# Attention and dense layers of a graph layer in one program, with the ELU of three chunks inside attention

## The edit

Attention and the dense layers are one program with one memory layout, so that the weights of the dense layers, their high and low parts and the first chunk's transposes are done before attention ends. The ELU of the first three chunks is done in attention, one tile of 128 rows for every two heads of the following chunk: VectorE fills empty rows with one operation and takes the reciprocal (`fix`), GpSimd divides (`quotient`), VectorE takes the minimum with zero (`divide`), ScalarE the exponential (`exp`), VectorE the rest (`elu`). The last chunk's four tiles are done by VectorE and ScalarE between the layers of the first chunk, and VectorE divides them. The residual `x` is loaded straight into `x2` and is no longer read and rewritten by GpSimd: the bias of layer 4 is a matmul ahead of its products. ScalarE writes the high part of a hidden layer before its full copy, and TensorE waits for the parts one at a time. Five experts' weights are split between the chunks, and the choice of the two experts for three chunks stands at the end in one piece instead of three. The experts' program is the same but for one wait.

```diff
+            def quotient(eng, t):
+                eng.wait_ge(rden_s, t + 1)
+                eng.tensor_tensor(by_head(spare(t // TC)[:, t % TC, :]), num[:, t, :, 0:D],
+                                  rden[:].unsqueeze(2).broadcast_to([P, H, D]), ALU.mult).then_inc(h_out, 1)
 ...
                 def _(pool):
 ...
                         pool.tensor_tensor(mine, own[:, :, 0, :], own[:, :, 1, :], ALU.add).then_inc(head_done, 1)
+                        if c and h % 2 == 0:
+                            quotient(pool, (c - 1) * TC + h // 2)
 ...
                 def _(act):
+                    def exp(t, tile):
+                        act.wait_ge(min_s, t + 1)
+                        act.activation(tile, tile, ACT.Exp).then_inc(exp_s, 1)
 ...
+                        c, at = divmod(n - 2, H)
+                        if c >= 1 and at % 2 == 0:
+                            exp((c - 1) * TC + at // 2, e_sb[:])
 ...
                 def _(dve):
 ...
-                        dve.tensor_tensor(gap[:], colsum[:], empty[:, i, :].unsqueeze(2).broadcast_to([P, H, DX]), ALU.mult).then_inc(gap_s, 1)
-                        dve.wait_ge(gap_s, c * TC + i + 1)
-                        dve.tensor_tensor(mine, mine, gap[:], ALU.add).then_inc(fixed, 1)
 ...
+                    def fix(t):
+                        dve.wait_ge(flag_s, 2 * (t // TC + 1))
+                        dve.scalar_tensor_tensor(num[:, t], colsum[:], empty[:, t % TC:t % TC + 1], num[:, t], ALU.mult, ALU.add).then_inc(fixed, 1)
+                        dve.wait_ge(fixed, t + 1)
+                        if t:
+                            dve.wait_ge(h_out, t)
+                        dve.reciprocal(rden[:], num[:, t, :, D]).then_inc(rden_s, 1)
+
+                    def divide(t, low):
+                        mine = spare(t // TC)[:, t % TC, :]
+                        if t >= NT - TC:
+                            quotient(dve, t)
+                        dve.wait_ge(h_out, t + 1)
+                        if t and t < NT - TC:
+                            dve.wait_ge(enc_s, t)
+                        dve.tensor_scalar(low, mine, 0.0, None, ALU.min).then_inc(min_s, 1)
+
+                    def elu(t, low):
+                        mine = spare(t // TC)[:, t % TC, :]
+                        dve.wait_ge(exp_s, t + 1)
+                        dve.scalar_tensor_tensor(mine, low, -1.0, mine, ALU.add, ALU.max).then_inc(enc_s, 1)
 ...
                     for n in range(HEADS):
+                        c, h = divmod(n, H)
+                        earlier = (c - 1) * TC + h // 2
                         convert(n)
                         if n + 1 < HEADS:
 ...
                             masks(NHALF * (n + 1))
                             masks(NHALF * (n + 1) + 1)
+                        else:
+                            elu(earlier, e_sb[:])
+                            cut_weights()
+                            enc_lo(0)
                         collect(n)
-                        mean_where_empty(n)
+                        if c and h == 0:
+                            flags(c - 1)
+                        if c and h % 2 == 0:
+                            fix(earlier)
+                        if c and h % 2 and n + 1 < HEADS:
+                            elu(earlier, e_sb[:])
                         if n + 1 < HEADS:
                             masks(NHALF * (n + 1) + 2)
                             masks(NHALF * (n + 1) + 3)
+                        if c and h % 2 == 0:
+                            divide(earlier, e_sb[:])
 ...
+                    flags(NC - 1)
+                    last_divide(0)
+                    last_divide(1)
+                    for c in range(NC + 1):
+                        if c < NC:
+                            hidden_lo(c, 0, 0)
+                        if c:
+                            norm(c - 1)
+                        if c < NC:
+                            hidden_lo(c, 1, 1)
+                        if c:
+                            norm_lo(c - 1)
+                        if c == 0:
+                            last_elu(0)
+                            last_elu(1)
+                            last_divide(2)
+                        if c < NC:
+                            hidden_lo(c, 2, 0)
 ...
+                        if c + 1 < NC:
+                            enc_lo(c + 1)
+                        if c < NC:
+                            layer_out(c)
+                        if 1 <= c < NC:
+                            early_lo(c - 1)
 ...
                 def _(pe):
 ...
+                            if n == HEADS - 1 and at == NHALF - 1:
+                                turn_enc(0)
 ...
+                    for c in range(NC + 1):
+                        if c < NC:
+                            layer1(c)
+                        if c:
+                            turn_norm(c - 1)
+                        if c < NC:
+                            layer2(c)
+                        if c:
+                            gate(c - 1)
+                        if c < NC:
+                            layer3(c)
+                        if c:
+                            turn_scores(c - 1)
+                        if c + 1 < NC:
+                            turn_enc(c + 1)
+                        if c < NC:
+                            layer4(c)
```

More of the change, by code:

```diff
@@ L119, in layer_kernel @@
+        xn = (xn_a, xn_b)
+        xt_hi, xt_lo = zip(xt0, xt1, xt2, xt3)
         rows = spare_adj[0:2 * H, 0:N]
-        wh_ring = spare_adj.rearrange("p (r c) -> p r c", c=F)
+        wh_ring = spare_adj[:].rearrange("p (r c) -> p r c", c=F)
         WR = 4
[L124 to L133, removed]
@@ L134, in layer_kernel @@
-        uv = sb(attention, "uv", [P, NT, H, 2, PARTS, DX], BF16)
-        xn = (xn_a, xn_b)
-        with ExitStack() as st:
[L137 to L156, removed]
@@ new lines, in layer_kernel, with weight @@
+        layers = [("w2", w2, F1, F2), ("w3", w3, F2, F3), ("gate", gate_w, F, E), ("w4", w4, F3, F), ("w1", w1, F, F1)]
+        cut, raw = {}, {}
+        def weight(stack, name):
+            k, m_ = {n: (k_, w_) for n, s_, k_, w_ in layers}[name]
+            with ExitStack() as lent:
+                pad(lent, k // P * m_ * 4)
+                raw[name] = sb(lent, name + "_raw", [P, k // P, m_])
+            cut[name] = (sb(stack, name + "_hi", [P, k // P, m_], F32R), sb(stack, name + "_lo", [P, k // P, m_], F32R))
@@ new lines, in layer_kernel @@
+        num_kept = ExitStack()
+        num = sb(num_kept, "num", [P, NT, H, DX], side="right")
+        with ExitStack() as lay:
+            pad(lay, H * P * 2)
+            pad(lay, NT * H * 2 * 4)
+            pad(lay, UV)
+            sg = sb(lay, "sg", [P, RH, GH, JG, CH], F8)
+            pad(lay, N * 2)
+            e_sb = sb(lay, "e_sb", [P, F])
+            pad(lay, NT * H * 4)
+            weight(lay, "w1")
+            with ExitStack() as lent:
+                b4_raw = sb(lent, "b4_raw", [96, F])
+                b4_rest = sb(lent, "b4_rest", [96, F])
+            weight(lay, "w4")
+            adj8_1 = sb(lay, "adj8_1", [P, NT, CH], U8)
+            m1 = sb(lay, "m1", [P, RH, GH, JG, CH], F8)
+            weight(lay, "w2")
+            weight(lay, "w3")
+            weight(lay, "gate")
+            sums = sb(lay, "sums", [P, 2, TC, 2, DX])
+            b4_rows = sb(lay, "b4_rows", [96, F], BF16)
+            b1_sb, b2_sb, b3_sb = sb(lay, "b1_sb", [P, F1 // P]), sb(lay, "b2_sb", [P, F2 // P]), sb(lay, "b3_sb", [P, F3 // P])
+            rden = sb(lay, "rden", [P, H])
+            most = sb(lay, "most", [P, TC])
+            empty = sb(lay, "empty", [P, TC])
@@ new lines, in layer_kernel @@
+        adj8 = (adj8_0, adj8_1)
+        with ExitStack() as lay:
+            pad(lay, P * 2)
+            scores = sb(lay, "scores", [P, NT, E])
+            sel = sb(lay, "sel", [P, NT, E])
+            prefix_sb = sb(lay, "prefix_sb", [P, 2, P], BF16)
+            gb_sb = sb(lay, "gb_sb", [P, E])
+            tri = sb(lay, "tri", [P, E * E])
+            stats2 = sb(lay, "stats2", [P, TC, 6])
+            mv2 = sb(lay, "mv2", [P, TC, 2])
+            rstd2 = sb(lay, "rstd2", [P, 2 * TC])[:, 0:TC]
+            half2 = sb(lay, "half2", [P, 2 * TC])[:, 0:TC]
+            eps2 = sb(lay, "eps2", [P, 2 * TC])[:, 0:TC]
+            pad(lay, H * P * 2 + NT * H * 2 * 4 - P * 2 - 2 * NT * E * 4 - 2 * P * 2 - E * 4 - E * E * 4 - TC * 32 - 3 * TC * 8)
+            x2 = sb(lay, "x2", [P, NT, F])
+            with ExitStack() as lent:
+                ew_raw = sb(lent, "ew_raw", [P, E, KF, F])
+            ew_lo = sb(lay, "ew_lo", [P, E, KF, F], F32R)
+            with ExitStack() as lent:
+                pad(lent, XC)
+                e3_sb = sb(lent, "e3_sb", [P, TC, F])
+                pad(lent, XC)
+                pad(lent, 2 * XC)
+                et_hi = sb(lent, "et_hi", [P, KF, CH], F32R)
+                et_lo = sb(lent, "et_lo", [P, KF, CH], F32R)
```

(151 more changed lines are left out.)

632 lines of the change are left out of this document (234 added, 398 removed).

## The program it belongs to

```python
Wh = einsum('nf,hfd->hnd', x, W)
e = leaky_relu(e_src[:, :, None] + e_dst[:, None, :], 0.2)
att = softmax(where(adj > 0, e, -9e15))
h = elu(einsum('hnm,hmd->hnd', att, Wh))
enc = transpose(h, (1, 0, 2)).reshape(2048, 512)
out = relu(enc @ W1.T + b1)      # 512 -> 256
out = relu(out @ W2.T + b2)      # -> 128
out = relu(out @ W3.T + b3)      # -> 256
x = x + out @ W4.T + b4          # -> 512
# then: x = x + mix of two experts of layernorm(x), chosen by a gate
```

## The kernel as it stood

| | before |
|---|---|
| median of 3 runs | 836.21 us (836.08 to 838.32) |
| profiled execution | 836.25 us, span 834.4 us |
| TensorE busy | 687.1 us (82%) |
| VectorE busy | 621.1 us (74%) |
| ScalarE busy | 467.3 us (56%) |
| GpSimd busy | 239.1 us (29%) |

### Its profile

One profiled execution on the slowest core, in us unless ns is written; L12 is line 12 of the kernel. 1 busy time (PEld: TensorE's weight loads), 2 busy tenths in 40 slices (PEclk: granted clock), 3 DMA queues, 4 the chain that ended last, 5 costly groups with the idle time before them and its releaser, 6 DMA issues. The chain is left out here.

```text
span 834.4 us, 14809 instructions
## 1 busy us (share of the span) xinstructions
PE 687.1 (82%) x5649; PEld 602.2 (72%) x5650; DVE 621.1 (74%) x915; ACT 467.3 (56%) x749; POOL 239.1 (29%) x193
## 2 busy tenths in 40 slices
PE   4999859999999999999999725777864699999600
PEld 3677529999999999999999723655642488888500
DVE  6587978888899889988988595897879834343454
ACT  4654879888888888888888133545363011112000
POOL 1700001122222221122222295542040423232375
PEclk9899959999999999999999957999975599999955
DMA  9120011111011111100000088141113255555497
GB/s 312 59 74 26 0 51 51 53 52 52 29 50 52 52 52 52 52 26 2 2 2 2 3 294 326 50 153 51 50 51 105 64 169 159 170 158 169 147 298 250
DMA packets 37994, 78.66 MB, mean 94 GB/s; under 512 B 4592, under 2 KB 5872, under 8 KB 37904
## 3 DMA queue, kind: packets, MB, share of 16 engines
q1 hardware_dynamic: 32256, 59.24, 20.1%
q0 software_dynamic: 5680, 18.62, 8.7%
HBM read 59.23 MB, written 20.45 MB: 95 GB/s over the span
## 5 line engine op out<-in xcount | busy, mean ns | idle before, releaser
L600 ACT ACTIVATE sg<-p_s,d_bias 128x512 fp8e4<-128x512 f32 x512 | 299.0, 747 | 49.4 <-PE p_s L679 49.4
L698 PE MATMUL p_acc<-uv,sg 128*128 128x195 bf16 x2048 | 258.0, 248 | 2.8 <-DVE sg L613 2.8
L704 PE MATMUL p_acc<-uv,m 128*128 128x195 bf16 x2048 | 257.9, 248 | 0.0
L698 PEld LDWEIGHTS p_acc<-uv,sg 128*128 128x128 fp8e4 x2048 | 181.2, 98 | 7.5 <-DVE sg L613 3.7
L704 PEld LDWEIGHTS p_acc<-uv,m 128*128 128x128 fp8e4 x2048 | 180.5, 98 | 0.5 <-DVE m L618 0.3
L584 POOL TENSOR_TENSOR sums<-sums,scale 128x520 f32<-128x520 f32 x32 | 44.5, 1389 | 354.2 <-DVE sums L629 354.2
L618 DVE TENSOR_TENSOR m<-sg,adj 128x512 uint32<-128x512 uint32 x128 | 102.6, 801 | 4.4
L613 DVE SCALAR_TENSOR_TENSOR sg<-sg,adj 128x512 uint32<-128x512 uint32 x128 | 100.1, 782 | 7.4 <-ACT sg L600 7.3
L629 DVE TENSOR_REDUCE sums<-p_acc 128x130 f32<-128x390 f32 x128 | 72.1, 564 | 42.3 <-PE p_acc L704 33.6
L1270 ACT ACTIVATE xt_hi<-p_t 128x512 fp32r<-128x512 f32 x39 | 23.3, 598 | 119.1 <-PE p_t L1412 119.1
L1355 DVE TENSOR_TENSOR ring<-p_y,eb_bc 128x512 f32<-128x512 f32 x39 | 27.0, 692 | 73.7 <-PE p_y L1426 72.1
(11 more groups left out here) (244 smaller groups left out, 1025.2 us busy)
## 6 DMA issues: line engine op xcount, KB each, us to landing
adj_in<-in_adj_t SPq DMA_DIRECT2D x32, 512.0 KB, 3.6
y_d<-ring SPq DMA_DIRECT2D x39, 256.0 KB, 3.3
ew_raw<-in_expert_w SPq DMA_DIRECT2D x8, 1024.0 KB, 10.4
num<-in_x SPq DMA_DIRECT2D x4, 1024.0 KB, 7.1
xn_d<-num SPq DMA_DIRECT2D x4, 1024.0 KB, 4.6
out_x<-x SPq DMA_DIRECT2D x16, 256.0 KB, 4.2
xs<-in_x SPq DMA_DIRECT2D x3, 1024.0 KB, 10.9
eb_bc<-in_expert_b SPq DMA_DIRECT2D x8, 256.0 KB, 4.8
```

Source lines behind the costliest of these rows:

```text
L600: act.activation(sg[:, half % RH, g % GH, j, :], p_s[:, n % 2, :], ACT.Sign, bias=d_bias[:, t, h:h + 1], saturate=False).then_inc(sign_don ...
L698: pe.matmul(p_acc[:, i, DXX // 2:DXX], sg[:, ring, g, j, here], uv[:, first + j, h, 1].rearrange("p k d -> p (k d)"), start=(first + j == ...
L704: mm = pe.matmul(p_acc[:, i, 0:DXX // 2], m1[:, ring, g, j, here], uv[:, first + j, h, 0].rearrange("p k d -> p (k d)"), start=False, stop ...
```

## A guess before measuring

TensorE was taken to set attention's pace, and the dense chunks to wait for normalisations stretched by GpSimd. From 836.2 us, 20 for layer 1's earlier start and 18 for the chunks came off: 798 us, 788 to 809 (8 in 10).

## Timing with the edit

New time over old: 0.9507, so faster.

The changed kernel takes 795.66 us (median of 4, 793.80 to 796.68) where the kernel before, in the same rounds, takes 836.28: a ratio of 0.9507, 95% interval 0.9483 to 0.9531. The profiled execution took 796.25 us, its span is 794.4.

A forecast was written before the change was run, and what follows sets the result against it.

The forecast's parts named there:

- Attention keeps its length: Attention: added work fits the slack of VectorE and ScalarE beside busy TensorE; length unchanged apart from 2 to 3 us of transposes.
- The case given for a slower kernel: Attention: twelve GpSimd divisions each stretch VectorE's masks by 4.2 us and TensorE waits; 50 us more, 848 us; chance slower 0.04.
- VectorE's four new operations: Attention: VectorE gains four operations per tile of at most about 0.6 us each, about 23 us over twelve tiles.
- An early start worth 20 us: Between attention and layer 1: that work moves into attention's slack, so layer 1 begins near 478, not 498.5; 20 us gained.
- 17 to 18 us off the chunks: Four dense chunks: without GpSimd's wide additions, divisions and minima, each chunk loses 4 to 5 us, 17 to 18 in all.
- the term that the prediction priced: Each chunk's four normalisations: 6.14 us beside GpSimd's wide additions, 1.92 alone; 4.2 us on the path since TensorE waits.
- What was to be given back: First chunk's layers: the last chunk's ELU, now between them, may give back 1 or 2 us of the chunks' gain.

## Afterwards

### Why the prediction was right

The prediction was 798 us, 788 to 809, and the time is 795.66.

**The main cause.** The change gains 40.6 us, and two things make it. Layer 1 of the first chunk starts at 479.2 us in place of 498.5, because the ELU, transposes and weight splitting that it waits for are done while TensorE multiplies for attention. And the four chunks of the dense layers take 95.1 us in place of 117.6, chiefly because GpSimd no longer runs additions, divisions and minima of 128x2048 there. Those held VectorE, and TensorE waited for VectorE: with those operations moved to the other engines or left out in the kernel before, and nothing else changed, the chunks took 99.0 us.

**Attention keeps its length: right.** It was read from TensorE being busy for all 200 us of a stretch in which VectorE was busy for 178 and ScalarE for 170. Afterwards VectorE was busy for 185 and ScalarE for 174, and TensorE still for 200; from first to last matmul attention took 356.3 us in place of 355.7, with 1.9 us of transposes now inside it. The case given for a slower kernel, that divisions on GpSimd stretch the masks, was half right: the first mask operation went from 783 to 913 ns on average in that stretch, but TensorE didn't wait for it. With the twelve divisions on VectorE the mean was 842 ns, so a division on GpSimd cost the masks about 0.6 us (65.7 - 60.6 us over the eight of that stretch) and not 4.2; that kernel took 796.6 us, no measurable difference. VectorE's four new operations took 26.0 us over the twelve tiles where the prediction put 23 and "at most about 0.6 us" each: the filling of empty rows took 0.87 and the last ELU step 0.68.

**An early start worth 20 us: right.** It measured 19.3 us (498.46 to 479.17). In the kernel before, the 23.35 us from the last attention matmul to layer 1 were 12.84 of waiting until the first chunk's ELU was done, 3.67 of its transposes and 6.84 of waiting for its split into high and low parts:

```profile
487.95 3.67 PE L1076 MATMUL p_t<-id_sb,h_sb 128*128 128x128 f32 x16 [12.84 <-DVE h_sb L930]
...
498.46 2.04 PE L1070 MATMUL p_m<-et_hi,w_hi 128*128 128x512 f32 x4 [6.84 <-DVE et_lo L935]
```

With the dense layers taken in the order of chunks 3, 2, 1, 0, so that the first chunk's ELU can't lie in attention, layer 1 started at 494.3 us and the kernel took 808.6 us. So about 15 us of the start belong to that chunk's ELU and transposes; the other 4 (the program boundary, the weights and the filling of empty rows on GpSimd) were not separated by a run.

**17 to 18 us off the chunks: the mechanism right, the operations that it was priced by wrong, and one term missing.** The chunks gained 22.6 us. The prediction took the lengthening of one group of normalisations, 6.14 us in place of 1.92, and counted it once per chunk. In the trace it happened once: the sixteen took 11.9 us before and 7.7 after, 4.2 less in all. The larger part was in the twenty low parts of the hidden layers, each an operation with two inputs in on-chip memory: 27.2 us before and 13.8 after, 13.4 less. Together that is 17.6 us, by luck the number predicted.

TensorE's waits for those low parts added up to 20.1 us before (12.8 ahead of layers 2 and 3, 7.3 ahead of layer 4) and to 1.9 after (and 2.0 for high parts), which is nearly all of the fall of its idle time in the chunks, 28.7 to 10.3 us. Its waits for the normalisations, the term that the prediction priced, were 5.1 us before and 5.6 after: in the changed kernel that term gave nothing. With GpSimd's additions, divisions and minima taken out of the dense layers of the kernel before (the bias of layer 4 left out, minima to ScalarE, divisions to VectorE), the waits for the low parts were 9.1 us and those for the normalisations 1.2; the chunks took 99.0 us in place of 117.6 and the kernel 819.2 in place of 835.6. With three operations of 128x2048 put back on GpSimd, one each beside the normalisations of three chunks of the changed kernel, it took 816.9 us, the chunks 19.3 us more. Why TensorE waits 5.6 us for the normalisations of the changed kernel, each of its usual length, was not separated by a run. So it was in the main the removal of those operations from GpSimd, not the removal of the ELU from this stage, that made the chunks shorter.

The term that was missing is TensorE's finer waits and the high part written ahead of the full copy. With the old waits and order the changed kernel took 800.6 us, and the chunks 99.0: 4 to 5.6 us that the prediction left out. The time fell within the range because the fall of the waits for low parts and this gain stood in for the term that gave nothing.

**What was to be given back.** The prediction gave 1 or 2 us to the last chunk's ELU between the first chunk's layers. In the order 3, 2, 1, 0, with that ELU ahead of the layers, the chunks took 1.6 us less. From the end of layer 4 to the end the changed kernel took 1.9 us more (220.2 against 218.3); the prediction had nothing there. About 0.9 of it lies ahead of the routing program (18.4 us from the end of layer 4 in place of 17.4), where the choice of experts for three chunks now ends late: its last operation starts at 591.5 us, the routing program's first on VectorE at 592.6. No run shows that this is the reason, and the other 0.9 was not traced to a cause.

### What to carry to other kernels

When GpSimd and VectorE work in the same stage, look in the timeline for VectorE operations far above their usual length: one beside a wide GpSimd operation can cost as much as that operation, and it costs time only where TensorE waits for VectorE (19 us in the dense layers for three such operations put back; none in attention, where GpSimd's divisions are 128x512 and TensorE didn't wait for the masks). Fill the slack of a stage that one engine bounds with the next stage's first chunk, and price that by the gap from the last matmul of one to the first of the other. Before one collision is multiplied by the number of chunks, count in the trace how often it happens, and add up the excess of each VectorE group over its undisturbed length.

### What the runs showed of the hardware

VectorE wasn't slowed in proportion beside GpSimd but held: a normalisation of one tile, 0.54 us otherwise, took up to 5.60 us beside a GpSimd operation of 5.4, and a low part of 0.69 us up to 4.16. Of those that can be told apart in the timelines, each ended between 1.2 us before GpSimd's operation and 0.6 us after it (the ends on GpSimd are rough). One that had begun 0.16 us ahead of GpSimd's operation took 0.63 us. An operation with one of its two inputs in the accumulator memory (`p_t`) was not held: the timeline of the kernel before has four of them (0.62 us each) beside a division of 3.6 us.

```profile
495.84 3.62 POOL L816 TENSOR_TENSOR h_sb<-num,rden 128x2048 f32<-128x2048 f32 x1
495.85 2.47 DVE L935 TENSOR_TENSOR et_lo<-p_t,et_hi 128x512 fp32r<-128x512 f32 x4
```

A wait of TensorE can cost more than its length. In the changed kernel with one operation of 128x2048 per chunk put back on GpSimd, it idled for 7.26 us, and the 16 transposes behind that took 3.68 us at a granted clock of 0.50, the lower of its two levels (1.2 and 2.4 GHz). Without that operation it idled for 2.19 us there, and they took 1.97 us at 1.00. The granted clock of the whole chunk was 0.89 in place of 1.00. The changed kernel's second to fourth chunks ran at 1.00, those of the kernel before at 0.93 to 0.94, so part of what the chunks gained is clock (of the 22.6 us, 4.1 are TensorE's busy time, which fell although 16 products of the bias came in). The Trainium skill, TensorE: Matmul & The Clock Gate, section What's actually happening, says that the clock is halved by default and that activity releases it; these rows agree.
